# A tuned three-layer field-interaction kernel: two PSUM banks for layer 1, one shared bank for fields and stacked product, two tiles a chunk on VectorE

### What does this kernel compute?

```python
h = x
directs = []
for i, (W, b) in enumerate(zip(Ws, bs)):
    O, H = W.shape[0], h.shape[1]
    z = jnp.einsum('bhd,bmd,ohm->bod', h, x, W.reshape(O, H, F))
    z = jax.nn.relu(z + b[None, :, None])
    if i < n_layers - 1:
        h, direct = (z[:, :O // 2, :], z[:, O // 2:, :])
    else:
        direct = z
    directs.append(direct)
return jnp.sum(jnp.concatenate(directs, axis=1), axis=-1)
```

### What was edited?

Layer 1 gets two accumulators, used in turn by even and odd chunks. The last tile of granule 1 is split by ScalarE and VectorE, as that of granule 3 was; both go through the one `prod_d` bank. `fields4` and `spare` become one bank, `shared`, which is filled first with the fields of a chunk and, every second chunk, with one factor of the stacked product of two chunks (`x_pair`), multiplied in place. The lists of ScalarE and VectorE are put in a new order that differs between odd and even chunks. The first loads are cut finer and the two halves of `w0` come in one array. TensorE runs 19 small products of zeros ahead of and between the first tiles. One tile of granule 1 of chunk 0 is split, and the weights' low part `w1_lo` is made in four parts.

```diff
-OPENING_SPLIT = ((0, 0, 2, 2, 2), (3, 2, 2, 2, 3))
-CLOSING_SPLIT = (0, 3, 3, 3, 3)
+OPENING_SPLIT = ((0, 1, 2, 2, 2), (3, 2, 2, 2, 3))
+CLOSING_SPLIT = (0, 2, 3, 3, 3)
-DVE_GRANULE = 3
+DVE_GRANULES = (1, 3)
+IDLE_PRODUCTS = ((10, 2, 4, 0), (0, 3, 0, 0))
 def dve_split(i, j):
-    return DVE_TILES if i and j == DVE_GRANULE else 0
+    return int(i > 0 and j in DVE_GRANULES)
...
-        acc1 = psum("acc1", [P, CHUNK])
-        fields4 = psum("fields4", [P, CHUNK])
-        spare = psum("spare", [P, CHUNK])
+        acc1 = [psum(f"acc1{place}", [P, CHUNK]) for place in range(2)]
+        shared = psum("shared", [P, CHUNK])
...
# loads
             load_near_part(0, 0, NEAR + 1, opening_loaded[0])
             load_w0(0, slice(0, 1))
-            load_w0(1, slice(1, T0))
-            load_near_part(0, NEAR + 1, NEAR + 3, opening_loaded[1])
-            load_near_part(0, NEAR + 3, NEAR_TILES, xn_loaded[0])
-            sp.dma_start(b0s[:, :], b0).then_inc(b0_loaded, 16)
+            load_near_part(0, NEAR + 1, NEAR + 2, opening_loaded[1])
+            load_w0(1, slice(1, 3))
+            load_near_part(0, NEAR + 2, NEAR_TILES, xn_loaded[0])
+            load_w0(2, slice(3, T0))
+            load_pair(0, slice(0, FIELDS))
             load_near_part(1, 0, NEAR + 1, opening_loaded[2])
             load_near_part(1, NEAR + 1, NEAR_TILES, xn_loaded[1])
+            sp.dma_start(b0s[:, :], b0).then_inc(b0_loaded, 16)
...
# TensorE
             def opening(i, acc):
                 for t in range(GROUP):
+                    for _ in range(IDLE_PRODUCTS[i][t]):
+                        pe.matmul(prod_d[:, 0:P], v[:, 0:P], v[:, 0:P], start=True, stop=True)
...
-                    pe.wait_ge(stack_lo_ready, i)
-                    pe.matmul(acc0[:, :], w0_hi[0:3 * FIELDS, GROUP, :], stack[:, :], start=False,
+                    pe.wait_ge(stack_lo_ready, (i + 1) // 2)
+                    pe.matmul(acc0[:, :], w0_hi[0:STACKED, GROUP + (i + 1) % 2, :], stack[:, :], start=False,
                               stop=True).then_inc(granule_done, 1)
...
-                    pe.wait_ge(h2_ready, i)
-                    pe.wait_ge(direct1_ready, i)
+                if i > 1:
+                    pe.wait_ge(h2_ready, i - 1)
+                    pe.wait_ge(direct1_ready, i - 1)
...
-                    layer1(i, j, acc0 if i == last else acc1)
+                    layer1(i, j, acc1[i % 2])
...
# VectorE
+            def multiply_d(i, j, fields, by):
+                d = dve_number(i, j)
+                if d > 1:
+                    dve.wait_ge(lo_d_ready, d - 1)
+                dve.tensor_tensor(prod_d[:, :], fields[:, GROUP - 1, :], by, ALU.mult).then_inc(prod_d_ready, 1)
...
+            def make_stack_product(p):
+                dve.wait_ge(pair_ready, p)
+                dve.wait_ge(xp_loaded, 16 * (p + 1))
+                dve.tensor_tensor(shared[0:STACKED, :], shared[0:STACKED, :], xp[:, 1, :],
                                   ALU.mult).then_inc(stack_prod_ready, 1)
...
+                if i % 2:
+                    if 0 < i < last:
+                        layer0(number(i, 0), i + 1)
+                    layer1(i, 1)
+                    if i < last:
+                        make_stack_product((i + 1) // 2)
+                    if i:
+                        make_lo_d(i, 1)
+                    if i < last:
+                        make_stack_lo((i + 1) // 2)
+                    layer1(i, 2)
+                    layer1(i, 3)
+                    layer1(i, 4)
+                    if i > 2:
+                        use_u((i - 3) // 2)
+                    sum_pair(i)
+                    if i:
+                        make_lo_d(i, 3)
+                else:
+                    if 0 < i < last:
+                        layer0(number(i, 0), i + 1)
+                    layer1(i, 1)
+                    layer1(i, 2)
+                    if i:
+                        make_lo_d(i, 1)
+                    layer1(i, 3)
+                    layer1(i, 4)
+                    if i:
+                        make_lo_d(i, 3)
...
# ScalarE
+            def copy_pair(p):
+                act.wait_ge(xp_loaded, 16 * (p + 1))
+                act.wait_ge(prod_ready, number(2 * p - 1, 0) + 1)
+                act.activation(shared[0:STACKED, :], xp[:, 0, :], ACT.Copy).then_inc(pair_ready, 1)
...
+                elif i % 2:
+                    if 0 < i < last:
+                        make_hi(i, 0)
+                    if i < last:
+                        copy_pair((i + 1) // 2)
+                    make_hi(i, 1)
+                    if i < last:
+                        make_stack_hi((i + 1) // 2)
+                    leave_hidden0(i, 1)
+                    leave_direct0(i)
+                    if i + 2 <= last:
                         copy_fields(i + 2)
+                    make_hi(i, 2)
+                    make_hi(i, 3)
+                    if i < last:
+                        leave_hidden0(i + 1, 0)
+                    make_hi(i, 4)
+                    leave1(i - 1)
+                else:
+                    leave_direct0(i)
+                    if 0 < i < last:
+                        make_hi(i, 0)
+                    make_hi(i, 1)
+                    leave_hidden0(i, 1)
+                    if i + 2 <= last:
+                        copy_fields(i + 2)
+                    make_hi(i, 2)
+                    leave1(i - 1)
+                    make_hi(i, 3)
+                    make_hi(i, 4)
+                    if i < last:
+                        leave_hidden0(i + 1, 0)
```

More of the change, by code:

```diff
@@ L23 @@
 GROUP = 4
-T0 = GROUP + 1
+T0 = GROUP + 2
 T1 = 2 * ROT
-X4, NEAR, STACK = 0, 1, 1 + GROUP
-NEAR_TILES = STACK + 1
+X4, NEAR = 0, 1
+NEAR_TILES = NEAR + GROUP
+STACKED = 3 * FIELDS
 XN_RING = 3
@@ L105, in cin_kernel @@
         xn = sb("xn", [P, XN_RING, NEAR_TILES, CHUNK])
+        res = xn[:, chunks % XN_RING, 0:2, :].rearrange("p t c -> p (t c)")[:, 0:4 * (P + 1)].rearrange(
+            "p (r c) -> p r c", c=P + 1)
         xf = sb("xf", [P, XF_RING, GROUP, CHUNK])
@@ L111, in cin_kernel @@
         lo = sb("lo", [P, RING, MOST, CHUNK], F32R)
-        hi_d = sb("hi_d", [P, DVE_TILES, CHUNK], F32R)
-        lo_d = sb("lo_d", [P, DVE_TILES, CHUNK], F32R)
-        stack = sb("stack", [3 * FIELDS, CHUNK], F32R)
+        hi_d = sb("hi_d", [P, len(DVE_GRANULES), CHUNK], F32R)
+        lo_d = sb("lo_d", [P, len(DVE_GRANULES), CHUNK], F32R)
+        xp = sb("xp", [STACKED, 2, CHUNK])
+        stack = sb("stack", [STACKED, CHUNK], F32R)
         h2 = sb("h2", [P, CHUNK])
@@ L125, in cin_kernel @@
         acc0 = psum("acc0", [P, CHUNK])
-        acc1 = psum("acc1", [P, CHUNK])
-        fields4 = psum("fields4", [P, CHUNK])
-        spare = psum("spare", [P, CHUNK])
+        acc1 = [psum(f"acc1{place}", [P, CHUNK]) for place in range(2)]
+        shared = psum("shared", [P, CHUNK])
         u = psum("u", [P, CHUNK])
         h1 = psum("h1", [P, 2, CHUNK])
-        prod_d = psum("prod_d", [P, DVE_TILES, CHUNK])
-        w0_loaded = [sem(f"w0_loaded{part}") for part in range(2)]
+        prod_d = psum("prod_d", [P, CHUNK])
+        zeros_ready = sem("zeros_ready")
+        w0_loaded = [sem(f"w0_loaded{part}") for part in range(3)]
         w1_loaded = [sem(f"w1_loaded{half}") for half in range(2)]
@@ L152, in cin_kernel @@
         lo_d_ready = sem("lo_d_ready")
+        pair_ready = sem("pair_ready")
         stack_prod_ready = sem("stack_prod_ready")
@@ L222, in _ @@
             load_far(1)
+            sp.wait_ge(stack_prod_ready, 1)
+            load_pair(1, slice(0, STACKED))
             load_xt(0)
@@ L235, in _ @@
                     load_far(i + XF_RING)
+                if i % 2 and (i + 3) // 2 < pairs:
+                    sp.wait_ge(stack_prod_ready, (i + 3) // 2)
+                    load_pair((i + 3) // 2, slice(0, STACKED))
                 if i % 2 and 3 <= i and (i - 3) // 2 + 2 < pairs:
@@ L259, in contract @@
                 if parts_d:
[L260 to L266, removed]
+                    d, at = dve_number(i, j), dve_place(j)
+                    pe.wait_ge(hi_d_ready, d)
+                    pe.matmul(acc[:, :], w_hi[whole], hi_d[:, at, :], start=False, stop=False)
+                    pe.matmul(acc[:, :], w_lo[whole], hi_d[:, at, :], start=False, stop=False)
+                    pe.wait_ge(lo_d_ready, d)
+                    pe.matmul(acc[:, :], w_hi[whole], lo_d[:, at, :], start=False, stop=False)
                 if parts:
@@ L287, in opening @@
                 for t in range(GROUP):
-                    if i == 0 and t < 2:
-                        pe.wait_ge(w0_summed, t + 1)
+                    for _ in range(IDLE_PRODUCTS[i][t]):
+                        pe.matmul(prod_d[:, 0:P], v[:, 0:P], v[:, 0:P], start=True, stop=True)
+                    if i == 0:
+                        pe.wait_ge(w0_summed, (t + 1) // 2 + 1)
                     if t < GROUP - 1:
@@ L313, in turn @@
```

(151 more changed lines are left out.)

88 lines of the change are left out of this document (50 added, 38 removed).

### Where does the old version spend its time?

One profiled execution on the slowest core, in us unless ns is written; L12 is line 12 of the kernel. 1 busy time (PEld: TensorE's weight loads), 2 busy tenths in 40 slices (PEclk: granted clock), 3 DMA queues, 4 the chain that ended last, 5 costly groups with the idle time before them and its releaser, 6 DMA issues.

```text
span 523.1 us, 5439 instructions
## 1 busy us (share of the span) xinstructions
PE 508.2 (97%) x1890; PEld 346.3 (66%) x1890; DVE 459.2 (88%) x346; ACT 446.1 (85%) x542; POOL 479.0 (92%) x164
## 2 busy tenths in 40 slices
PE   3989999999999999999999999999999999999996
PEld 1356766767667676766767676677666767676674
DVE  4899898989989899998989999999898989999762
ACT  1789989898998989889898998989899898998951
POOL 0399999999999999999999999999999999999991
PEclk9999999999999999999999999999999999999999
DMA  7945555342555424455433455534355542442000
GB/s 268 415 198 202 202 212 200 138 165 111 208 202 210 184 96 158 177 211 202 171 154 107 192 202 211 200 112 159 143 211 202 203 165 91 178 187 91 0 1 20
DMA packets 13850, 88.40 MB, mean 169 GB/s; under 512 B 2176, under 2 KB 4608, under 8 KB 5760
## 3 DMA queue, kind: packets, MB, share of 16 engines
q1 hardware_dynamic: 13824, 88.06, 43.6%
HBM read 87.79 MB, written 0.26 MB: 168 GB/s over the span
## 4 chain that ended last, share of the span: by engine, by line
PE 95%; ACT 1%; DMA 1%; issue 1%; DVE 1%; POOL 0%; SPq 0%; DVEq 0%; ACTq 0%
PE acc L252 31%; PE acc L270 18%; PE acc L257 18%; PE acc L258 18%; PE u L305 3%; PE acc L266 1%; PE acc L263 1%; PE acc L262 1%; PE acc L333 1%; DMA xn<-in_x_near 1%; PE acc L294 1%; ACT h L540 0%; POOL w_lo L499 0%; DVE prod L406 0%; ACT h L535 0%
## 5 line engine op out<-in xcount | busy, mean ns | idle before, releaser
L505 POOL TENSOR_TENSOR lo<-prod,hi 128x1536 fp32r<-128x1536 f32 (+1 forms) x157 | 473.2, 3062 | 12.7 <-ACT hi L515 12.7
L515 ACT ACTIVATE hi<-prod 128x1536 fp32r<-128x1536 f32 (+1 forms) x157 | 202.7, 1309 | 38.1 <-DVE prod L372 35.9
L257 PE MATMUL acc<-hi,w_hi 128*128 128x512 f32 x407 | 222.9, 548 | 0.0
L372 DVE TENSOR_TENSOR prod<-xf,h 128x2048 f32<-128x2048 f32 x64 | 146.3, 2286 | 24.7 <-PE acc L270 22.4
L252 PE MATMUL acc<-prod,w1s 128*128 128x512 f32 x328 | 162.6, 595 | 2.2 <-issue 1.3
L258 PE MATMUL acc<-hi,w_lo 128*128 128x512 f32 x407 | 160.3, 394 | 0.0
L372 DVE TENSOR_TENSOR prod<-xn,h 128x2048 f32<-128x2048 f32 x64 | 129.7, 2026 | 7.1 <-PE acc L270 3.9
L270 PE MATMUL acc<-lo,w_hi 128*128 128x512 f32 x407 | 120.3, 395 | 0.0
L257 PEld LDWEIGHTS acc<-hi,w_hi 128*128 128x128 f32 x407 | 76.7, 189 | 48.3 <-issue 35.5
L258 PEld LDWEIGHTS acc<-hi,w_lo 128*128 128x128 f32 x407 | 76.7, 189 | 48.1 <-issue 37.4
L270 PEld LDWEIGHTS acc<-lo,w_hi 128*128 128x128 f32 x407 | 77.0, 189 | 18.5
(11 more groups left out here) (51 smaller groups left out, 270.4 us busy)
## 6 DMA issues: line engine op xcount, KB each, us to landing
xn<-in_x_near SPq DMA_DIRECT2D x30, 1536.0 KB, 6.4
xf<-in_x_far SPq DMA_DIRECT2D x32, 1024.0 KB, 6.7
xn<-in_x_near SPq DMA_DIRECT2D x4, 512.0 KB, 5.8
xt<-in_x_cols SPq DMA_DIRECT2D x16, 128.0 KB, 6.1
xn<-in_x_near SPq DMA_DIRECT2D x1, 1024.0 KB, 9.5
w1s<-in_w SPq DMA_DIRECT2D x2, 512.0 KB, 10.7
out<-w0b_res SPq DMA_DIRECT2D x1, 258.0 KB, 2.8
w0a<-in_w_straight SPq DMA_DIRECT2D x1, 256.0 KB, 3.8
```

What stands on the lines that cost most here:

```text
L257: pe.matmul(acc[:, :], w_hi[t], hi[:, place, t, :], start=False, stop=False)
L372: dve.tensor_tensor(prod[:, n % RING, 0:whole, :], fields[:, 0:whole, :], by.unsqueeze(1).broadcast_to([P, whole, CHUNK]), ALU.mult).then_ ...
L505: pool.tensor_tensor(lo[:, place, some, :], prod[:, place, some, :], hi[:, place, some, :].bitcast(F32), ALU.subtract).then_inc(lo_ready, 1)
L515: act.activation(hi[:, n % RING, some, :], prod[:, n % RING, some, :], ACT.Copy).then_inc(hi_ready, 1)
```

### What were the times without the change?

| what | value |
|---|---|
| time, median of 3 runs | 524.31 us (524.22 to 526.0) |
| the profiled execution's own time / its span | 525.03 us / 523.1 us |
| PE (TensorE) busy | 508.2 us, 97% |
| POOL (GpSimd) busy | 479.0 us, 92% |
| DVE (VectorE) busy | 459.2 us, 88% |
| ACT (ScalarE) busy | 446.1 us, 85% |
| mean granted TensorE clock | 0.999 |
| share of the chain that ended last | PE 95%, ACT 1%, DMA 1%, DVE 1% |
| TensorE's waits of over 0.5 us | L294 for DVE prod 7.9 us, L252 1.3 us and 0.8 us |
| VectorE, mean of one: `prod_d` / `lo_d` / product into `spare` / `stack` low part | 690 / 685 / 685 / 688 ns |
| VectorE, product of 4 tiles / of 3 tiles | 2,283 / 1,754 ns |
| ScalarE, `stack` high part / copy of `fields4` | 578 / 603 ns |

### What happened to the run time?

The edit saved 1.2% of the run time.

The changed kernel takes 518.86 us (median of 4 runs, 518.28 to 519.44) against 524.83 us of the kernel before in the same comparison (4 runs): 5.97 us less, a ratio of 0.9883 with a 95% interval of 0.9869 to 0.9896. The profiled execution took 518.28 us with a span of 516.5 us; the span before was 523.1 us.

What follows compares the result with a forecast made beforehand. The prediction took TensorE to bound the kernel: 524.3 us less 5.3 us for the split tiles and 2.0 us for the opening gives 517.0 us, 8 times in 10 between 513.0 and 523.5 us.

Steps and rivals of the forecast that it cites:

- The tile: TensorE, steady chunks: a plain tile of 0.86 us becomes a split one of 0.69 us, 31 x 0.17 = 5.3 us less.
- The other engines: Chunks of about 15.5 us: GpSimd fits with 15.4 us, ScalarE pays 0.60 us more, VectorE 0.16 us more.
- The opening: Kernel start: products of zeros and finer loads end the first accumulation some 3 us sooner, of which 2 us count.
- The way to slower: Odd chunks: TensorE's layer 0 waits 0.35 us for ScalarE in each of 30 chunks, 10.5 us, giving 527.5 us; slower 0.09.
- The second bank: Layer 1's second accumulator takes little off, since only one wait for that eviction shows.

### Why was the prediction right, and where its sum was off?

The prediction said 517.0 us (513.0 to 523.5 us) from two terms: 5.3 us for one plain tile of a chunk turned into a split one, and 2.0 us for the opening. Measured were 518.86 us against 524.83 us, 5.97 us less. **The main cause is the one tile per chunk that TensorE contracts split and no longer plainly:** with that tile alone taken back the kernel took 523.19 us, so it carries 4.33 us. Two terms were mis-sized in opposite ways: the opening gave 0.56 us by the first layer-2 products and not 2.0 us, and a wait for layer 1's eviction that was counted as next to nothing was worth 1.00 us. That the sum missed by only 1.9 us is in part luck.

**The tile, right.** A plain tile of each chunk becomes a split one, which was to save TensorE 0.17 us. TensorE bounded the steady chunks before and does after (it has 95% and 89% of the chain of work that ended last): a plain tile is two passes 0.43 us apart, a split one three passes 0.23 us apart. A pair of chunks went from 31.17 to 30.84 us, 0.167 us a chunk. In time the tile gave 4.33 us and not 5.3 us. The forecast counted 31 tiles, the run without the tile takes back 30 (chunk 0's own stays), and the tiles of chunks 1 and 2 save TensorE work while it waits there anyway: ahead of layer 0 in chunk 2 it stands 0.64 us without the tile and 1.47 us with it, and the first layer-2 products start at 61.95 us without the tile and 61.93 us with it.

**The other engines, right.** GpSimd was to fit with 15.4 us in a chunk of 15.5 us; the chunk is 15.42 us and GpSimd's low parts take 474.3 us (473.2 before). ScalarE was to pay 0.60 us a chunk; its roundings of such tiles (`hi_d`) grew from 18.6 to 36.8 us. VectorE was to pay 0.16 us a chunk, some 5 us in all; by its groups it pays +21.3 for `prod_d`, +21.4 for `lo_d`, -16.7 for the shorter products and -20.4 for the stacked steps, 5.6 us. (Its busy time on the page fell, from 459.2 to 454.6 us: neighbours overlap in the records, as a product at 35.06 us that takes 1.75 us and the next at 36.72 us, and are counted once there. All groups together grew from 472.2 to 477.5 us.) A cut of one tile from a product gives back 0.53 us and costs 0.69 us as an instruction of its own: 2,283 - 1,750 = 533 ns against 689 ns, so some 0.16 us of each are fixed. The Trainium skill, "VectorE: DVE Perf Modes", in its section on the TRN2 errata, gives (N + 151) / 0.96 for a float32 addition of two tensors, 691 ns at 512 and 2,291 ns at 2,048 elements. The multiplications here, with 689 and 2,283 ns, agree within 0.4%.

**The opening, the step that failed.** The prediction said that products of zeros, which keep TensorE at work ahead of its first tiles, and finer loads end the first accumulation some 3 us sooner and that 2 us of it count. The first accumulation ended 1.9 us sooner (13.47 against 15.39 us). ScalarE's first eviction then waited until 13.83 us for the load of `b0`, which the change issues later. Layer 1 of chunk 0 began 0.98 us sooner, layer 0 in chunk 1 1.51 us sooner, and in chunk 2 TensorE stood 1.47 us, so that only 0.27 us was left there. By the first layer-2 products, with chunk 2's split tile on top, it was 0.56 us. The start is then not TensorE's: VectorE works almost without a gap from 18.9 to 48.6 us, and with the products of zeros left out the kernel took 518.69 us, the same. Without them two passes of the opening were 0.84 us apart and six took 4.62 us; with them two took 1.10 us and four 2.21 us. The profile's granted clock reads full (1.00, 2.4 GHz) in that stretch of both. What TensorE gains in pace it mostly loses again in waits for VectorE and ScalarE: of the zeros' gain 0.29 us was left at the first layer-2 products. The Trainium skill, "TensorE: Matmul & The Clock Gate", Part 1, gives start-to-start times at 1.2 and 2.4 GHz that differ by about two, and 0.84 us in the opening beside 0.43 us in the steady chunks is that ratio, though no row here shows the lower level.

**The way to slower, seen once and not thirty times.** The prediction named TensorE's wait for layer 0's accumulator, which ScalarE now empties behind granule 1's rounding, at 0.35 us in each of 30 chunks. It spoke of odd chunks, of which only 15 are followed by a layer 0, and yet counted 30. The wait came once, 1.47 us in chunk 2, an even one, right behind the stretch in which VectorE worked without a gap; behind it, from 62 to 500 us, TensorE shows no wait of over 0.3 us. With ScalarE's order exchanged in chunk 2 alone the first layer-2 products came 1.26 us sooner, but 0.46 us of it was left at the last ones: TensorE stood 0.73 and 0.29 us in the two chunks after. The time was 517.99 us, too close to 518.86 us for a verdict.

**The second bank, too small a role.** The prediction counted next to nothing for it, as only one wait for that eviction showed. The wait was worth 1.00 us: with one tile per chunk taken back but two banks and the new orders kept, the pair of chunks that took 32.17 us takes 31.17 us. The bank and the orders changed together, so which of them removed it is not shown. But the wait is not what the rest of the change is for: the tile put alone into the kernel before made it 46.9 us slower (571.88 us), with VectorE waiting 50.8 us for ScalarE's rounding of that tile (`hi_d`) and TensorE 40.7 us for layer 1's one bank. Putting granule 1's rounding ahead of ScalarE's evictions took that kernel from 571.88 to 554.73 us, with VectorE then waiting 28.8 us for ScalarE's stacked step, and shortening the stacked steps in even chunks took it to 558.66 us (one run). Neither is enough; that order, room and bank together make the tile payable is shown by the changed kernel, and how they share it stays open.

### What carries over to other kernels?

Where one engine is saturated, count its passes and read the gain off a mark that recurs, not off busy shares: here 0.167 us a chunk was forecast, and found. An operation that costs little in work can cost much by its place in another engine's list: before one is added to a tight ring, follow who waits for it and what stands ahead of it there. Ask of time won in an opening whether the engine that fills the rings got faster too: here TensorE ended its first accumulation 1.9 us sooner, and 0.56 us were left 50 us later.

### What was not expected?

One more split tile in granule 1, 0.6 us more on ScalarE and 0.85 us on VectorE a chunk (0.69 + 0.69 - 0.53), made the kernel before 9% slower with every engine at 90% or less (TensorE 512.8, GpSimd 480.5, VectorE 478.4 and ScalarE 460.3 of 570.1 us): two lists in fixed order that wait for each other lost 1.5 us a chunk here. And products of zeros brought TensorE's passes in the opening near the steady pace, without a measurable effect on the time (518.69 us without, 518.86 us with).
